# An attention and mixture-of-experts block on one core: in each sequence's fourth step the second projection moves ahead of the second pair's transposes, and VectorE makes their copy

## The chip, the cores and the metric

One core of a Trainium2 chip runs the whole program. The metric is the device time of one execution in microseconds (us), the median over repeated runs.

## The reference

32 sequences of 256 tokens, 128 features each, go through two layers; everything is float32.

```python
q, k, v = (einsum('bse,hed->bhsd', x, W) + b  for W, b in ((Wq, bq), (Wk, bk), (Wv, bv)))   # 16 heads of 64
attn = softmax(where(causal, q @ k.T / 8, -inf))
x = layernorm(x + concat_heads(attn @ v) @ Wo + bo)
xn = layernorm(x) * gamma + beta
w, idx = top_k(softmax(xn @ router_w.T / 1.5), 2)          # 8 experts, two per token
y = sum over the two experts of w * (silu(xn @ W1[e]) @ W2[e])     # 128 -> 512 -> 128
x = layernorm(x + y)
```

The change lies in the attention part alone.

## The kernel before

The program has one instruction stream for each engine, written out by hand; semaphores order them, and each engine takes its own instructions strictly in the order of its stream. TensorE does matmuls and transposes, ScalarE (`act`) the exponentials and copies out of PSUM, VectorE (`dve`) the row maxima, the scaling by the reciprocal sums and copies, GpSimd the residual, the first norm and the scatter of tokens into the experts' queues, SyncE the loads and stores.

First come 32 sequences, then the experts' steps, then the last norm. Each sequence `n` has four steps `q` = 0 to 3, numbered through as `d = 4 n + q`. A step handles four heads, as two pairs (`pair` 0 and 1), and the streams are software pipelined: in step `d` TensorE computes

- the scores of step `d` for both pairs (`scores`, L1259 and L1262), into `ps_s[:, pair]`, two PSUM banks for each pair;
- the q and k projections of step `d + 1` (`first_pair` and `second_pair`, both `qk_projection`, L1237), into `ps_a[:, pair]`;
- the transposes of the probabilities of step `d - 1` (`first_transposes` and `second_transposes`, L1280, six for a pair), back into `ps_s[:, pair]`, whose scores VectorE has by then read;
- in the steps 1 and 3 of a sequence the attention outputs of two earlier steps (L1272), and in each step one more piece: the values' projection, the output projection, a transpose of the next input or of the normed rows `z` (L1480, only in the fourth step).

Between them stand the copies out of PSUM. ScalarE's `evacuate_qk` (L662 for q, L663 for k) copies one pair's projections to `qk` and adds 1 to `qk_done`. The six transposes of a pair are copied to `pt` by one instruction of 128 x 768 elements: `first_pt` for pair 0 (adds to `pt_first_done`), `second_pt` for pair 1 (adds to `pt_second_done`). In steps 0 to 2 ScalarE makes the first (L721) and VectorE the second (L1057). In the fourth step of each sequence but the last they change places: VectorE makes the first (L1124), ScalarE the second (L755), between its two `evacuate_qk`.

The scores of the next step start with these two waits for each pair, at L1387 and L1389:

```python
pe.wait_ge(qk_done, d * 2 + pair + 1)
if d >= 2:
    pe.wait_ge((pt_first_done, pt_second_done)[pair], d - 1)
scores(pair)
```

After the scores of a sequence's first step come the values' projection of the sequence before (`second_half_of_v`, L1237 into `ps_b` and `ps_f`) and the next q and k projection. VectorE begins a step with the masked row maxima (L938, L942) as soon as the scores are there; ScalarE takes the exponentials from them (L673, L676); VectorE scales (`normalise`, L948 to L955) and then makes its `pt` copy. In the fourth step ScalarE, after the second `evacuate_qk`, also takes `xnt` from the transposes of `z` (L760) and copies attention outputs (`copy_outputs`, L706), in sequences 1 to 8 it rounds part of an expert's weights (L771).

Of the kernel before, what the change touches and what calls it, by code (L numbers as in the profile page):

```python
# [11 lines left out]
ACT = mybir.ActivationFunctionType  # L12
AX = mybir.AxisListType

P = 128
# [14 lines left out]
def postln_block(nc, x, wq, wk, wv, bq, bk, bv, wo, bo, gamma, beta, router_wt, w1, w2, out):  # L30
# [10 lines left out]
    LAST = SEQS * QUADS  # L41
# [16 lines left out]
    with ExitStack() as ctx:  # L58
# [60 lines left out]
        pt = sb("pt", [P, 2, 2, 2, 3 * P])  # L119
# [533 lines left out]
        def _(act):  # L653
# [69 lines left out]
            def step(n, q, d):  # L723
                if q == 1 and n in LATE:
                    router_exponentials(n)
                if q == 2 and n + 1 < SEQS:
                    round_input(n)
                if d < LAST:
                    for h in range(2):
                        exponentials(d, 0, h)  # L730
                if q == 0 and n in MID:
                    evacuate_second_v(n * 4, 1)
                if d == LAST - 1:
                    copy_outputs(d - 3)
                if d < LAST:
                    for h in range(2):
                        exponentials(d, 1, h)
                if d >= 3 and q in (1, 3) and d < LAST - 1:
                    copy_outputs(d - 3)
                if d == LAST - 1:  # L740
                    copy_outputs(d - 2)
                if d == LAST - 1:
                    first_pt(d)
                    act.wait_ge(zt_ready, n)
                    act.activation(xnt[:], ps_f[:, 0:S], ACT.Identity, scale=gamma_sb[:, 0:1],
                                   bias=beta_sb[:, 0:1]).then_inc(xnt_done, 1)
                if d + 1 < LAST:
                    evacuate_qk(d + 1, 0)
                if 1 <= d < LAST - 1 and q < 3:
                    first_pt(d)  # L750
                if q == 2 and n in MID:
                    copy_projection(n)
                if q == 3 and d < LAST - 1:
                    act.wait_ge(pt_second_ready, d)
                    act.activation(pt[:, (d - 1) % 2, 1], ps_s[:, 1, :, 0:3 * P], ACT.Copy).then_inc(pt_second_done, 1)  # L755
                if d + 1 < LAST:
                    evacuate_qk(d + 1, 1)
                if q == 3 and 1 <= n < SEQS - 1:
                    act.wait_ge(zt_ready, n)
                    act.activation(xnt[:], ps_b[:, 0:S], ACT.Identity, scale=gamma_sb[:, 0:1], bias=beta_sb[:, 0:1]  # L760
                                   ).then_inc(xnt_done, 1)
                if 3 <= d < LAST - 1 and q in (1, 3):
                    copy_outputs(d - 2)
                if q == 2 and n == SEQS - 1:
                    evacuate_second_v(n * 4 + 4, 1)
                if q == 3 and 1 <= n <= E:
                    e = n - 1
                    act.wait_ge(w1_loaded, 16)
                    if e >= 2:
                        act.wait_ge(w1_stored[e % 2], e // 2 * 16)  # L770
                    act.activation(w1_part[:, e % 2, 0].bitcast(F32R), w1_raw[:, e], ACT.Copy).then_inc(w1_hi_done, 1)  # L771
                if q == 0 and n < SEQS:
                    evacuate_second_v(n * 4 + 2, 0)
# [57 lines left out]
        def _(dve):  # L831
# [234 lines left out]
            def step(n, q, d):  # L1066
                if d < LAST:
                    dve.wait_ge(scores_ready, d * 2 + 1)
                    masked_maximum(d, 0, 0)
                    masked_maximum(d, 0, 1)  # L1070
                if q == 3 and n in MID:
                    variance(n)
                if d < LAST:
                    dve.wait_ge(scores_ready, d * 2 + 2)
                    masked_maximum(d, 1, 0)
                    masked_maximum(d, 1, 1)
                    if d == 0:
                        evacuate_first_v(1, 0)
                    if q == 0 and n in MID:
                        evacuate_first_v(n * 4 - 1, 1)  # L1080
                    if q == 1 and n in LATE:
                        reciprocals(d, 0)
                        find_top(n)
                        scale(d, 0, 0)
                        find_index(n)
                        scale(d, 0, 1)
                        find_gates(n)
                        reciprocals(d, 1)
                        find_chosen(n)
                        scale(d, 1, 0)  # L1090
                        find_any(n)
                        scale(d, 1, 1)
                    else:
                        normalise(d, 0)
                if q == 2 and n in LATE:
                    places(n)
                if q == 0 and n in LATE:
                    router_difference(n)
                if q == 2 and n + 1 < SEQS:
                    rest_of_xt(n + 2, (n + 1) % 2)  # L1100
                if q == 2 and n == SEQS - 1:
                    evacuate_first_v(n * 4 + 3, 1)
                if n in (SEQS - 3, SEQS - 2):
                    keep_counts(n, q)
                if n == 0 and q == 1:
                    dve.wait_ge(bo_ready, 1)
                    dve.tensor_tensor(bo_sb[:], ps_f[:, 0:D], bo_sb[:], ALU.add).then_inc(bo_done, 1)
                if d == 0:
                    rest_of_weights(1, 0)
                    rest_of_weights(1, 1)  # L1110
                if d == 1:
                    rest_of_weights(1, 2)
                if d == LAST - 1:
                    second_pt(d)
                if d < LAST and not (q == 1 and n in LATE):
                    normalise(d, 1)
                if q in (0, 2) and n >= 1:
                    second_pt(d)
                if q == 2 and n in MID:
                    residual(n)  # L1120
                    statistics(n)
                if q == 3 and d < LAST - 1:
                    dve.wait_ge(pt_first_ready, d)
                    dve.tensor_copy(pt[:, (d - 1) % 2, 0], ps_s[:, 0, :, 0:3 * P]).then_inc(pt_first_done, 1)  # L1124
                elif 1 <= d < LAST - 1 and (q == 1 or n == 0):
                    second_pt(d)
                if SEQS - 2 <= n and d < LAST - 1:
                    first_table(d - (SEQS - 2) * QUADS)
                if q == 0 and n in MID:
                    evacuate_first_v(n * 4 + 1, 0)  # L1130
# [102 lines left out]
        def _(pe):  # L1233
# [143 lines left out]
            def step(n, q, d):  # L1377
# [3 lines left out]
                def second_transposes():  # L1381
                    pe.wait_ge(max_done, min(d * 4 + 4, LAST * 4))
                    pe.wait_ge(probs_done, d * 2)
                    transpose_probs((d - 1) % 2, 1).then_inc(pt_second_ready, 1)
# [74 lines left out]
                if q == 3:  # L1459
                    if n == SEQS - 1:  # L1460
                        pe.wait_ge(v_second_done, n * 2 + 2)
                    else:
                        pe.wait_ge(xt_lo_done, n + 2)
                    outputs(d - 3)
                    if n == 0:
                        pe.wait_ge(bo_done, 1)
                    else:
                        pe.wait_ge(res_done, n)
                    outputs(d - 2)
                    if n < SEQS - 1:  # L1470
                        first_pair()
                    first_transposes(d)
                    second_transposes()
                    if n < SEQS - 1:
                        second_pair()
                    if 1 <= n < SEQS - 1:
                        pe.wait_ge(z_done, n)
                        pe.wait_ge(ot_done, d - 2)
                        for i in range(TILES):
                            ins = pe.transpose(ps_b[:, i * P:(i + 1) * P], z[:, (n - 1) % 2, i, 0:D], ident[:])  # L1480
                        ins.then_inc(zt_ready, 1)
                    if n == SEQS - 1:
                        pe.wait_ge(z_done, n)
                        pe.wait_ge(ot_done, LAST - 2)
                        for i in range(TILES):
                            ins = pe.transpose(ps_f[:, i * P:(i + 1) * P], z[:, (n - 1) % 2, i, 0:D], ident[:])
                        ins.then_inc(zt_ready, 1)
                        transpose_x(0)
# [148 lines left out]
```

## Time and profile before

| | |
|---|---|
| median of 3 runs | 1349.51 us (1348.79 to 1351.08) |
| the profiled execution's own time | 1345.27 us |
| its span, first to last instruction | 1343.5 us |
| granted TensorE clock, mean | 0.989 of full speed |
| 32 sequences end, experts' steps begin | near 990 us |

The profile records one execution. Times in it are in us from the span's start. Busy time is the time that an engine's instructions cover; matmuls are pipelined and their ends are modelled, so neighbouring ones overlap in the rows and a short stall of TensorE can lie hidden under a modelled end. Then the distance between two starts tells more than the idle time that a row names. `PE` is TensorE's matmuls, `DVE` VectorE, `ACT` ScalarE.

### The profile page before, as it was taken

Reading aid. Unit: us, or ns where it says so; the run is one execution under the profiler, and the core shown is the slowest. Engines: PE = TensorE matmul, PEld = TensorE weight load, DVE = VectorE, ACT = ScalarE, POOL = GpSimd, SP = SyncE. Lnnn points to the kernel's source line nnn. Section 1 sums busy time; section 2 is a strip of 40 time slices with the busy share of each in tenths; the row PEclk is TensorE's granted clock in tenths of the full one; section 3 lists DMA queues with packets and bytes.
Section 4 is the critical chain, followed back from the end, with each engine's and each line's share of the span. In section 5 each row is a group of like instructions: output and inputs, shape, how many; then the busy total and the mean of one; then the engine's idle time right before and its main releaser. Section 6 shows DMA issues by size and latency. Waiting matters only on the chain.

```text
span 1343.5 us, 36474 instructions
## 1 busy us (share of the span) xinstructions
PE 1285.7 (96%) x11106; PEld 1134.2 (84%) x11106; DVE 1094.6 (81%) x5169; ACT 1094.7 (81%) x3513; POOL 751.5 (56%) x1333
## 2 busy tenths in 40 slices
PE   7999999999999999999999999999997898899987
PEld 6888888888888888888888888888886888888883
DVE  7888888888888888888888888888975776777747
ACT  7999999998898998989889899898874566666637
POOL 2346666565565656556556566655665655545535
PEclk9999999999999999999999999999997899999999
DMA  5000001000000000000000000000334566666639
GB/s 203 6 21 29 29 34 37 30 29 29 14 14 14 13 14 18 22 14 14 14 14 13 14 13 14 18 22 14 140 112 139 182 201 194 203 198 194 196 109 335
DMA packets 58865, 98.21 MB, mean 73 GB/s; under 512 B 9377, under 2 KB 36132, under 8 KB 58417
## 3 DMA queue, kind: packets, MB, share of 16 engines
q1 hardware_dynamic: 49024, 78.67, 18.7%
q0 software_dynamic: 8640, 17.13, 3.7%
q8 instruction: 93, 1.52, 0.5%
q14 instruction: 100, 0.81, 0.2%
q10 hardware_dynamic: 1008, 0.08, 0.1%
HBM read 65.85 MB, written 30.91 MB: 72 GB/s over the span
## 4 chain that ended last, share of the span: by engine, by line
PE 82%; ACT 5%; issue 4%; DVE 4%; another core or an unknown queue 3%; POOL 1%; DMA 1%; SPq 0%; ACTq 0%; POOLq 0%; DVEq 0%
PE ps_a L1237 14%; PE ps_s L1280 12%; PE ps_s L1259 11%; PE ps_f L1315 7%; PE ps_b L1272 7%; PE ps_f L1272 6%; PE ps_s L1237 6%; PE ps_s L1262 4%; PE ps_b L1237 4%; PE ps_b L1529 3%; PE ps_f L1237 3%; PE ps_s L1594 2%; DVE f_y L1188 2%; PE ps_a L1529 2%
## 5 line engine op out<-in xcount | busy, mean ns | idle before, releaser
L673 ACT ACTIVATE f_y<-f_y,neg_max 128x256 f32<-128x256 f32 x512 | 256.5, 501 | 46.0 <-DVE neg_max L938 42.8
L938 DVE CUSTOM_DVE_ANT_0 f_y<-ps_s,mask 128x256 f32<-128x256 f32 x512 | 214.7, 419 | 62.1 <-PE ps_s L1262 61.8
L582 POOL TENSOR_TENSOR ot_lo<-f_y,ot_hi 128x512 fp32r<-128x512 f32 x128 | 164.8, 1287 | 116.1 <-PE ps_s L1262 110.8
L638 POOL DMA_INDIRECT y_tok<-f_y,m_dest x142 | 143.6, 1011 | 136.9 <-DVE m_dest L1143 97.2
L954 DVE TENSOR_SCALAR f_y<-f_y,inv_sums 128x256 f32<-128x256 f32 x512 | 195.1, 381 | 7.0
L676 ACT ACTIVATE f_y<-f_y,neg_max 128x128 f32<-128x128 f32 x512 | 200.1, 391 | 0.0
L1280 PE MATMUL ps_s<-ident,f_y 128*128 128x128 f32 x1536 | 195.3, 273 | 0.8 <-DVE f_y L955 0.8
L1259 PE MATMUL ps_s<-qk 64*128 64x256 f32 x1024 | 176.4, 421 | 6.0 <-ACT pt L721 3.1
L1280 PEld LDWEIGHTS ps_s<-ident,f_y 128*128 128x128 f32 x1536 | 171.8, 141 | 5.8 <-DVE f_y L955 0.9
L1237 PE MATMUL ps_a<-xt_hi,wqkv_hi 128*128 128x256 f32 x512 | 161.9, 316 | 0.0
L955 DVE TENSOR_SCALAR f_y<-f_y,inv_sums 128x128 f32<-128x128 f32 x512 | 161.4, 315 | 0.0
L1237 PE MATMUL ps_s<-m_xhi,m_w 128*128 128x256 f32 x568 | 127.6, 301 | 29.5 <-DVE f_y L1188 26.0
L552 POOL DMA_INDIRECT queue<-z,slot_now x128 | 128.3, 1002 | 35.9 <-issue 26.7
L942 DVE CUSTOM_DVE_ANT_0 f_y<-ps_s,mask 128x128 f32<-128x128 f32 x512 | 146.7, 287 | 0.0
L1188 DVE SCALAR_TENSOR_TENSOR f_y<-f_y,ps_s 128x512 f32<-128x512 f32 x142 | 93.6, 684 | 63.9 <-ACT f_y L808 32.6
L1237 PE MATMUL ps_a<-xt_hi,wqkv_lo 128*128 128x256 f32 x512 | 143.8, 281 | 0.0
L1237 PE MATMUL ps_a<-xt_lo,wqkv_hi 128*128 128x256 f32 x512 | 143.1, 279 | 0.0
L662 ACT ACTIVATE qk<-ps_a,bq_sb 128x256 f32<-128x256 f32 x256 | 119.2, 465 | 21.3 <-PE ps_a L1237 21.3
L808 ACT ACTIVATE f_y<-ps_s 128x512 f32<-128x512 f32 x142 | 79.9, 590 | 63.4 <-remote 34.3
L1237 PEld LDWEIGHTS ps_s<-m_xhi,m_w 128*128 128x128 f32 x568 | 96.7, 195 | 38.3 <-issue 18.5
L663 ACT ACTIVATE qk<-ps_a,bk_sb 128x256 f32<-128x256 f32 x256 | 119.4, 466 | 0.0
L577 POOL CAST ot_hi<-f_y 128x512 fp32r<-128x512 f32 x128 | 78.4, 613 | 62.9 <-ACT f_y L706 62.9
(233 smaller groups left out, 3620.8 us busy)
## 6 DMA issues: line engine op xcount, KB each, us to landing
m_w<-w_split SPq DMA_DIRECT2D x71, 512.0 KB
m_x<-queue SPq DMA_DIRECT2D x71, 133.0 KB
f_y<-y_tok SPq DMA_DIRECT2D x32, 256.0 KB, 6.7
queue<-empty SPq DMA_DIRECT2D x8, 532.0 KB
x_raw<-in_x SPq DMA_DIRECT2D x32, 128.0 KB
w_split<-f_y SPq DMA_DIRECT2D x8, 512.0 KB, 2.6
out_x<-f_y SPq DMA_DIRECT2D x16, 256.0 KB, 6.7
y_tok<-f_y,m_dest POOLq DMA_INDIRECT x142
```

The costliest lines, as they stand in the source:

```text
L582: pool.tensor_tensor(ot_lo[:, first:first + 2, :], ot[:, s % 2], ot_hi[:, first:first + 2, :].bitcast(F32), ALU.subtract).then_inc(ot_lo_d ...
L638: pool.indirect_dma_start(y_tok, bass.IndirectOffsetOnAxis(ap=m_dest[:, j % (2 * YBUFS), i:i + 1], axis=0), m_y[:, j % YBUFS, i, :], None, ...
L673: act.activation(row[:, 0:2 * P], row[:, 0:2 * P], ACT.Exp, scale=-1.0, bias=neg_max[:, pair, h, 0:1], accum_out=sums[:, d % 2, pair, h, 0:1])
L676: act.activation(row[:, 2 * P:3 * P], row[:, 2 * P:3 * P], ACT.Exp, scale=-1.0, bias=neg_max[:, pair, h, 1:2], accum_out=sums[:, d % 2, pa ...
L938: dve.tensor_tensor_reduce(out=row[:, 0:2 * P], in0=ps_s[:, pair, h, 0:2 * P], in1=mask[:].rearrange("p a b -> p (a b)"), scale=-1.0, scal ...
L942: dve.tensor_tensor_reduce(out=row[:, 2 * P:3 * P], in0=ps_s[:, pair, h, 2 * P:3 * P], in1=mask[:, 1, :], scale=-1.0, scalar=-MASKED, op0= ...
L954: dve.tensor_scalar(row[:, 0:2 * P], row[:, 0:2 * P], inv_sums[:, d % 2, pair, h, 0:1], None, ALU.mult)
L955: ins = dve.tensor_scalar(row[:, 2 * P:3 * P], row[:, 2 * P:3 * P], inv_sums[:, d % 2, pair, h, 1:2], None, ALU.mult)
L1237: ins = pe.matmul(dst, lhs, rhs, start=(i == 0), stop=(i == len(terms) - 1))
L1259: pe.matmul(ps_s[:, pair, h, 0:2 * P], qk[r, pair, 0, P:2 * P], qk[r, pair, 1, :], start=True, stop=True)
L1272: ins = pe.matmul(dst_bank[r, cols], v[:, k, c * P + h * DH:c * P + (h + 1) * DH], pt[:, s % 2, pair, h, src], start=(k == 0), stop=(k == ...
L1280: ins = pe.transpose(ps_s[:, pair, h, dst:dst + P], probs[:, buf, pair, h, src:src + P], ident[:])
```

## The change

In a sequence's fourth step TensorE computes `second_pair` ahead of `second_transposes` instead of behind them. ScalarE no longer copies the second pair's transposes there; it goes from the first `evacuate_qk` straight to the second. VectorE copies them, right behind its copy of the first pair's, with the function `second_pt` that it uses in the other steps. The last sequence's fourth step has neither projection nor these copies; 31 fourth steps change. No semaphore, buffer or wait value is changed.

```diff
@@ ScalarE, step(n, q, d)
                 if q == 2 and n in MID:
                     copy_projection(n)
-                if q == 3 and d < LAST - 1:
-                    act.wait_ge(pt_second_ready, d)
-                    act.activation(pt[:, (d - 1) % 2, 1], ps_s[:, 1, :, 0:3 * P], ACT.Copy).then_inc(pt_second_done, 1)
                 if d + 1 < LAST:
                     evacuate_qk(d + 1, 1)
@@ VectorE, step(n, q, d)
                 if q == 3 and d < LAST - 1:
                     dve.wait_ge(pt_first_ready, d)
                     dve.tensor_copy(pt[:, (d - 1) % 2, 0], ps_s[:, 0, :, 0:3 * P]).then_inc(pt_first_done, 1)
+                    second_pt(d)
                 elif 1 <= d < LAST - 1 and (q == 1 or n == 0):
                     second_pt(d)
@@ TensorE, step(n, q, d), q == 3
                     first_transposes(d)
-                    second_transposes()
                     if n < SEQS - 1:
                         second_pair()
+                    second_transposes()
                     if 1 <= n < SEQS - 1:
                         pe.wait_ge(z_done, n)
```

## Rows read from the trace of the kernel before

**Rows 1.** The page's part 1: busy us, share of the span, instructions.

```profile
PE 1285.7 (96%) x11106; PEld 1134.2 (84%) x11106; DVE 1094.6 (81%) x5169; ACT 1094.7 (81%) x3513; POOL 751.5 (56%) x1333
```

**Rows 2.** Busy time in one sequence's stretch; its heading names the columns.

```profile
core 0: us, PE busy (x) PEld busy (x) DVE busy (x) ACT busy (x) POOL busy (x), PEclk, DMA share, GB/s
618.25:648.80 30.54, 30.54 (x276) 26.68 (x276) 26.67 (x133) 27.47 (x95) 17.76 (x35) 1.00 0.05 15
```

**Rows 3.** TensorE's waits: tile and line, releaser, us in total, times, longest.

```profile
PE ps_s L1259 <- ACT qk L663: 2.2, 2, 1.8
```

**Rows 4.** TensorE in order of time, second step: start, length, instruction, count.

```profile
626.04 0.70 PE L1259 MATMUL ps_s<-qk 64*128 64x256 f32 x4
...
626.79 0.60 PE L1259 MATMUL ps_s<-qk 64*128 64x256 f32 x4
...
627.54 0.65 PE L1272 MATMUL ps_b<-pt,f_y 128*64 128x256 f32 x4
```

**Rows 5.** TensorE in order of time, from a fourth step into the next first.

```profile
615.92 1.47 PE L1280 MATMUL ps_s<-ident,f_y 128*128 128x128 f32 x12
617.15 0.36 PE L1237 MATMUL ps_a<-xt_hi,wqkv_hi 128*128 128x256 f32 x1
...
617.94 0.38 PE L1480 MATMUL ps_b<-ident,z 128*128 128x128 f32 x2
618.25 0.70 PE L1259 MATMUL ps_s<-qk 64*128 64x256 f32 x4
...
619.04 0.70 PE L1259 MATMUL ps_s<-qk 64*128 64x256 f32 x4
...
619.89 0.50 PE L1237 MATMUL ps_b<-wqkv_hi,xt_hi 128*128 128x512 f32 x1
```

**Rows 6.** ScalarE in order of time, the same stretch.

```profile
617.43 0.81 ACT L755 ACTIVATE pt<-ps_s 128x768 f32<-128x768 f32 x1 [0.45 <-PE ps_s L1280]
618.14 0.47 ACT L662 ACTIVATE qk<-ps_a,bq_sb 128x256 f32<-128x256 f32 x1
618.52 0.47 ACT L663 ACTIVATE qk<-ps_a,bk_sb 128x256 f32<-128x256 f32 x1
...
619.80 0.53 ACT L673 ACTIVATE f_y<-f_y,neg_max 128x256 f32<-128x256 f32 x1
```

**Rows 7.** VectorE in order of time, the same stretch.

```profile
616.95 0.95 DVE L1124 COPY pt<-ps_s 128x768 f32<-128x768 f32 x1
619.23 0.42 DVE L938 CUSTOM_DVE_ANT_0 f_y<-ps_s,mask 128x256 f32<-128x256 f32 x1 [1.33 <-PE ps_s L1262]
```

**Rows 8.** TensorE and VectorE, first step: six transposes, next matmul, their copy.

```profile
624.59 0.82 PE L1280 MATMUL ps_s<-ident,f_y 128*128 128x128 f32 x6
625.16 0.48 PE L1237 MATMUL ps_f<-wqkv_hi,xt_hi 128*128 128x512 f32 x1
...
625.45 0.96 DVE L1057 COPY pt<-ps_s 128x768 f32<-128x768 f32 x1 [0.24 <-PE ps_s L1280]
```

**Rows 9.** VectorE and TensorE, the first of the 31 joins.

```profile
37.45 0.94 DVE L1124 COPY pt<-ps_s 128x768 f32<-128x768 f32 x1
...
38.54 0.70 PE L1259 MATMUL ps_s<-qk 64*128 64x256 f32 x4 [0.35 <-DVE pt L1124]
...
39.27 0.41 PE L1259 MATMUL ps_s<-qk 64*128 64x256 f32 x2
```

**Rows 10.** VectorE and TensorE, the last of the 31 joins.

```profile
953.71 0.95 DVE L1124 COPY pt<-ps_s 128x768 f32<-128x768 f32 x1
954.57 0.55 DVE L871 TENSOR_TENSOR t_past<-t_cum,step_no 128x392 f32<-128x392 f32 x1
...
954.80 0.70 PE L1259 MATMUL ps_s<-qk 64*128 64x256 f32 x4 [0.42 <-DVE pt L1124]
...
955.53 0.41 PE L1259 MATMUL ps_s<-qk 64*128 64x256 f32 x2
```

**Rows 11.** All copies of these lines: duration in ns, shortest/median/longest; first and last start.

```profile
L755 ACT ACTIVATE pt<-ps_s x31: 794/810/814, 37.5 to 953.6; 128x768 f32<-128x768 f32 x31
...
L1057 DVE COPY pt<-ps_s x97: 943/950/958, 24.1 to 990.9; 128x768 f32<-128x768 f32 x97
...
L1124 DVE COPY pt<-ps_s x31: 945/950/952, 37.5 to 953.7; 128x768 f32<-128x768 f32 x31
```

## The prediction

> **What bounds the kernel now.** I read the page's busy shares first, then one sequence's stretch, then the waits, then the instructions in order of time, engine by engine. The shares give TensorE 96%, VectorE and ScalarE 81% each [rows 1]. One sequence (from the first scores of its first step to those of the next sequence) takes 30.54 us, with TensorE's records covering all of it and the granted clock at 1.00 [rows 2]; I found the same spacing, 30.54 or 30.56, from the fourth to the thirtieth of the 32 sequences. So inside a sequence TensorE's own queue sets the time, and an edit counts only where it makes TensorE start something sooner or later.
>
> The list of waits hardly shows such places, because a matmul's modelled end covers the short ones: under the scores (L1259) it puts only 2.2 us, in two cases, on ScalarE's copy of q and k [rows 3]. They show when two identical pieces of TensorE work are laid side by side. In the second step of a sequence nothing is late: the second scores start at 626.79, 0.75 after the first, and the work after them starts 0.75 later, 1.50 in all [rows 4]. At the start of the sequence (618.25) the first scores are followed by the second at 619.04, 0.79 later, and by the values' projection at 619.89, 0.85 after that: 1.64 [rows 5]. The pair loses 0.13 to 0.14 (0.126 by the unrounded starts), and the reason is in ScalarE's rows: L663, the last copy of the second projection, runs 618.52 to 618.99, and the second scores start 0.05 after its end [rows 6]. The first scores wait for nothing: their copy L1124 on VectorE ends at 617.90, 0.35 before [rows 7]. So at this point of every sequence, the join of a fourth step and the next first step, the path is second projection, ScalarE's two copies, second scores. The change touches this join, 31 times.
>
> **Part 1: the projection ahead of the second transposes.** No matmul is added. Before: six projection matmuls, twelve transposes, six projections, two transposes of z. After: six, six, six, six, two. Twelve transposes take 1.23 up to the next projection (615.92 to 617.15 [rows 5]); six ahead of a projection take 0.57 (624.59 to 625.16 [rows 8]), so spacing is 0.11 each and the last overlaps the next work by 0.08. The number of changes between projections and transposes is also the same, so the two transposes of z still start at 617.94 and the first scores at 618.25. Were one 0.08 overlap gained or lost, that is 0.08 x 31 = 2.5 us either way; I take 0.
>
> The second projection starts at 615.92 + 0.57 = 616.49 in place of 617.15. ScalarE starts its copy 0.99 after such a start (617.15 to 618.14), so at 617.48, where it is free: it used to stand idle 0.45 before 617.43 [rows 6]. Both copies are done 0.85 later, at 618.33 rather than 618.99. The wait on them is gone. That alone would give the pair its 1.50: 0.126 x 29 = 3.7 us gained (in the first and last of the 31 joins the second scores follow the first after 0.73 and do not wait for ScalarE [rows 9, 10]).
>
> **Part 2: what is late next.** The second scores also wait for the copy of the second pair's transposes, because they overwrite the same banks. Before, ScalarE made it at 617.43 to 618.24, 0.80 ahead of need [rows 6]. After, three things move it. The six transposes now end just in front of z's: the last starts 617.94 - 0.11 = 617.83 and its record ends 0.27 later, 618.10. VectorE starts such a copy 0.04 after that end where it stood waiting (record 624.59 + 0.82 = 625.41, copy 625.45 [rows 8]), so at 618.14; its first copy ends at 617.90 and so does not hold it up. It needs 0.95 (median of 97, 0.943 to 0.958), where ScalarE needed 0.81 [rows 11]: end 619.09. TensorE then starts its scores 0.15 after the end of a copy by VectorE (37.45 + 0.94 = 38.39 to 38.54 [rows 9]; 953.71 + 0.95 = 954.66 to 954.80 [rows 10]). This lag is longer than the 0.05 behind L663; I take 0.15, since it is the same wait on the same line, and keep 0.05 as the lower end. The second scores start at 619.24, against 619.04. Their length behind a wait stays about 0.85. Each regular join is 0.20 longer (0.10 with the short lag).
>
> The wait holds TensorE's queue alone: behind it stand the second scores, then the values' projection, then the next step. What those wait for comes earlier than now (ScalarE's L760 and its output copy move up by some 0.5), so no second delay joins in. Nor is there slack that takes the 0.20 back: the two other pairs per sequence that wait on ScalarE's q and k copies are timed from TensorE's own earlier work and shift with it.
>
> **What hides the rest.** ScalarE loses 0.81 per sequence; its first exponential of the next step now starts at 619.80 behind its output copies [rows 6] and could start some 0.1 earlier, worth nothing, since no late TensorE instruction depends on it. VectorE gains 0.95 in a gap it has: idle 1.33 up to 619.23 [rows 7], where it would be busy until 619.09. That leaves 0.14; past it the row maxima would slip, with another 0.24 of VectorE idle before its next pt copy [rows 8]. SyncE, GpSimd and their queues get no instruction and no new order.
>
> **First and last join.** In the first there is no z; the first copy ends at 38.39 and the second may start 0.09 before that, as L871 does behind L1124 (954.57 against 954.66 [rows 10]): 38.30 + 0.95 + 0.15 = 39.40, against 39.27 [rows 9]: 0.13. In the last, 954.57 + 0.95 + 0.15 = 955.67 against 955.53: 0.14. There L871 (0.55) and the maxima behind it slip some 0.2, inside that step's slack.
>
> **Sum.** 29 x 0.20 + 0.13 + 0.14 = 6.1 us. The profiled execution took 1345.27 (span 1343.5), so 1351.4 in its terms. It lies 4.2 under the median of the timed runs, 1349.51; the difference added there gives 1355.6, 0.45% slower.
>
> A rule that speaks against the engine chosen: ScalarE's copy out of PSUM took 0.81 and VectorE's 0.95, 0.14 apart [rows 11]. The Trainium skill (Perfetto Trace Analysis, "Optimizing Scalar/DVE Operations") puts the fixed access overhead on PSUM at about 125 ns for VectorE and 51 ns for ScalarE, and profiled latency at about twice that. By its plain difference, 0.07, each join would cost 0.13 and the sum be some 4 us, an estimate from that page; doubled it is 0.15, which the trace bears out, so the rows stand.
>
> **Rivals.**
> *Gain:* the qk wait goes and the new copy is in time. Each of 29 joins falls to 1.50: 3.7 us, so 1345.8. It needs the copy's end by 619.01 - 0.15 = 618.86, 0.23 sooner than my rows give; none of 128 VectorE copies took under 0.94 [rows 11]. For it: the qk wait really is the only one now. Chance 0.06.
> *No change:* to stay within 0.2% (2.7 us, about what a measurement can tell here) a join may cost at most 0.087. That needs the short lag and a little more, such as an overlap gained in the reordering. At the short lag alone it is 31 x 0.10 = 3.1, 1352.6. Chance 0.08 for within 0.2%.
> *More than forecast:* VectorE's chain becomes late as well. If the copy ends after 619.23 the maxima, the exponentials and the next pt copy slip; beyond 0.14 + 0.24 = 0.38 of lateness TensorE's next pair waits again. A copy that late would itself put the join at about 0.6, over 18 us in all, 1368. Against it: VectorE starts and copy lengths are regular to 0.02. Chance 0.04.
> *Forecast:* a join costs 0.10 to 0.27, that is 1352.6 to 1358: 0.82.
>
> Slower then has 0.86, within 0.2% 0.08, faster 0.06. The range runs from the short lag less about 1 us by which runs of one kernel differ, 1351.6, to 1358.0, the sum with one more 0.08 lost per join.
>
> **What would show it.** Right: the second scores of each first step start about 1.0 after the first ones in place of 0.79, 0.15 behind a second VectorE copy of 0.95 that begins some 0.25 after the first copy's end; ScalarE's L663 ends 0.7 before; a sequence takes 30.75. Wrong: the second scores 0.76 behind the first (gain), the first scores later than 0.31 behind z's transposes (the reorder costs TensorE), or VectorE's first maximum waiting no more for the scores (its chain is the bound).

## The result, and the profile after

The changed kernel is slower: median 1354.04 us of 10 runs, against 1348.90 of 11 runs of the kernel before; the ratio is 1.0039 (95% interval 1.0025 to 1.0052), that is 3.4 to 7.0 us. Measured once more on another chip it was 1.0049 (1.0035 to 1.0063). Forecast were 1355.6 and +6.1 us.

The same sequence's stretch as in [rows 2], now 30.77 long in place of 30.54; TensorE's records leave 0.07 of it uncovered:

```profile
core 0: us, PE busy (x) PEld busy (x) DVE busy (x) ACT busy (x) POOL busy (x), PEclk, DMA share, GB/s
622.63:653.40 30.77, 30.70 (x276) 26.74 (x276) 27.64 (x135) 27.10 (x94) 17.80 (x35) 1.00 0.05 15
```

TensorE in order of time through the join that answers to [rows 5]; the scores are now L1257, the projections L1235, the transposes L1278:

```profile
620.29 0.82 PE L1278 MATMUL ps_s<-ident,f_y 128*128 128x128 f32 x6
620.87 0.36 PE L1235 MATMUL ps_a<-xt_hi,wqkv_hi 128*128 128x256 f32 x1
...
621.66 0.82 PE L1278 MATMUL ps_s<-ident,f_y 128*128 128x128 f32 x6
622.32 0.38 PE L1478 MATMUL ps_b<-ident,z 128*128 128x128 f32 x2
622.63 0.70 PE L1257 MATMUL ps_s<-qk 64*128 64x256 f32 x4
...
623.62 0.70 PE L1257 MATMUL ps_s<-qk 64*128 64x256 f32 x4
...
624.47 0.50 PE L1235 MATMUL ps_b<-wqkv_hi,xt_hi 128*128 128x512 f32 x1
```

ScalarE in the same stretch, to be read beside [rows 6]:

```profile
621.86 0.48 ACT L662 ACTIVATE qk<-ps_a,bq_sb 128x256 f32<-128x256 f32 x1 [0.50 <-PE ps_a L1235]
622.24 0.47 ACT L663 ACTIVATE qk<-ps_a,bk_sb 128x256 f32<-128x256 f32 x1
...
624.07 0.51 ACT L673 ACTIVATE f_y<-f_y,neg_max 128x256 f32<-128x256 f32 x1 [0.28 <-DVE neg_max L935]
```

VectorE, beside [rows 7]; L1054 is the copy that it took over:

```profile
621.32 0.95 DVE L1121 COPY pt<-ps_s 128x768 f32<-128x768 f32 x1
622.51 0.96 DVE L1054 COPY pt<-ps_s 128x768 f32<-128x768 f32 x1 [0.24 <-PE ps_s L1278]
623.60 0.42 DVE L935 CUSTOM_DVE_ANT_0 f_y<-ps_s,mask 128x256 f32<-128x256 f32 x1
```

The reader is to see three things. From the first transposes (620.29) to the first scores (622.63) it takes 2.34, before 2.33 [rows 5]: the reorder costs TensorE nothing. ScalarE's last copy of q and k ends at 622.71, 0.91 before the second scores, where it used to end 0.05 before them. And VectorE, idle 0.24 until the transposes are there, copies from 622.51 to 623.47; the second scores start 0.15 after that, 0.99 behind the first in place of 0.78. The next work follows after 0.85, as before. All 29 regular joins (the 31 without the first and the last) read alike, 0.991 to 0.995.

### The profile page after: what moved, and what is told of

Read it like the earlier page. It is cut to its first block, busy times and chain, and to the rows that moved or that the text cites. A ratio compares the mean times of both kernels' runs of the same rounds, so it can differ in the third digit from the quotient of the medians.

```text
span 1354.0 us, 36474 instructions
## 1 busy us (share of the span) xinstructions
PE 1290.9 (95%) x11106; PEld 1135.4 (84%) x11106; DVE 1126.3 (83%) x5200; ACT 1083.2 (80%) x3482; POOL 751.8 (56%) x1333
## 4 chain that ended last, share of the span: by engine, by line
PE 82%; ACT 5%; issue 4%; another core or an unknown queue 4%; DVE 3%; DMA 1%; POOL 0%; SPq 0%; ACTq 0%; POOLq 0%; DVEq 0%
PE ps_a L1235 14%; PE ps_s L1278 12%; PE ps_s L1257 11%; PE ps_f L1313 7%; PE ps_b L1270 7%; PE ps_f L1270 6%; PE ps_s L1235 5%; PE ps_s L1260 4%; PE ps_b L1235 4%; PE ps_f L1235 3%; PE ps_b L1527 3%; PE ps_s L1592 2%; PE ps_a L1527 2%; DVE f_y L1186 2%
## 5 line engine op out<-in xcount | busy, mean ns | idle before, releaser
L935 DVE CUSTOM_DVE_ANT_0 f_y<-ps_s,mask 128x256 f32<-128x256 f32 x512 | 214.8, 420 | 25.6 <-PE ps_s L1260 21.6
L1278 PE MATMUL ps_s<-ident,f_y 128*128 128x128 f32 x1536 | 200.4, 273 | 0.8 <-DVE f_y L952 0.8
L1257 PE MATMUL ps_s<-qk 64*128 64x256 f32 x1024 | 176.5, 420 | 7.8 <-ACT pt L721 2.8
L1278 PEld LDWEIGHTS ps_s<-ident,f_y 128*128 128x128 f32 x1536 | 172.4, 141 | 5.9 <-DVE f_y L952 0.9
L1235 PE MATMUL ps_a<-xt_hi,wqkv_hi 128*128 128x256 f32 x512 | 161.9, 316 | 0.4 <-DVE wqkv_lo L836 0.4
L1235 PE MATMUL ps_s<-m_xhi,m_w 128*128 128x256 f32 x568 | 127.8, 301 | 33.3 <-DVE f_y L1186 26.3
L662 ACT ACTIVATE qk<-ps_a,bq_sb 128x256 f32<-128x256 f32 x256 | 119.2, 466 | 36.8 <-PE ps_a L1235 36.8
L1235 PE MATMUL ps_a<-xt_hi,wqkv_lo 128*128 128x256 f32 x512 | 143.7, 281 | 0.0
L1235 PE MATMUL ps_a<-xt_lo,wqkv_hi 128*128 128x256 f32 x512 | 143.2, 280 | 0.0
L1054 DVE COPY pt<-ps_s 128x768 f32<-128x768 f32 x128 | 121.8, 951 | 16.0 <-PE ps_s L1278 15.9
L1235 PEld LDWEIGHTS ps_s<-m_xhi,m_w 128*128 128x128 f32 x568 | 96.4, 194 | 43.3 <-issue 22.3
L663 ACT ACTIVATE qk<-ps_a,bk_sb 128x256 f32<-128x256 f32 x256 | 119.2, 466 | 0.0
```

What stands on the lines that cost most here:

```text
L935: dve.tensor_tensor_reduce(out=row[:, 0:2 * P], in0=ps_s[:, pair, h, 0:2 * P], in1=mask[:].rearrange("p a b -> p (a b)"), scale=-1.0, scal ...
L1235: ins = pe.matmul(dst, lhs, rhs, start=(i == 0), stop=(i == len(terms) - 1))
L1257: pe.matmul(ps_s[:, pair, h, 0:2 * P], qk[r, pair, 0, P:2 * P], qk[r, pair, 1, :], start=True, stop=True)
L1278: ins = pe.transpose(ps_s[:, pair, h, dst:dst + P], probs[:, buf, pair, h, src:src + P], ident[:])
```

## The experiments

Theory A: a join is as long as the latest of three things, the scores themselves (0.757), the copies of q and k, and the second pair's `pt` copy. Rival B: VectorE's extra load is what costs. Rival C: TensorE's new order is.

The table has the distance from a join's first to its second scores and a sequence's length (medians from the fourth to the thirtieth sequence by the traces), and the timed ratio to the kernel before on the same chip; where the ratio is missing the kernel was profiled and not timed against the one before.

| kernel | join | sequence | ratio (95%) |
|---|---|---|---|
| before | 0.781 | 30.555 | |
| changed | 0.993 | 30.760 | 1.0039 (1.0025 to 1.0052) |
| copy alone | 0.781 | 30.555 | 1.0013 (0.9995 to 1.0031) |
| order alone | 0.918 | 30.713 | 1.0018 (0.9994 to 1.0043) |
| engines swapped | 0.993 | 30.760 | 1.0045 (1.0026 to 1.0064) |
| copy in halves | 0.757 | 30.477 | 0.9985 (0.9959 to 1.0012) |
| changed, waits swapped | 0.901 | 30.680 | |
| before, waits swapped | 0.873 | 30.651 | |
| halves, waits swapped | 0.757 | 30.438 | 1.0000 (0.9986 to 1.0014) |
| the same, second run | 0.757 | 30.433 | 0.9976 (0.9965 to 0.9987) |
| halves in two steps | 0.757 | 30.286 | 0.9968 (0.9951 to 0.9985) |
| the same, second run | 0.757 | 30.293 | 0.9965 (0.9954 to 0.9977) |
| before, against itself | 0.781 | 30.555 | 0.9990 (0.9979 to 1.0001) |
| changed, second run | 0.993 | 30.760 | 1.0049 (1.0035 to 1.0063) |

### The copy alone

```diff
 # against the changed kernel: TensorE's order of before
                     first_transposes(d)
+                    second_transposes()
                     if n < SEQS - 1:
                         second_pair()
-                    second_transposes()
```

> Only the copy's engine is changed: VectorE makes the second copy of the fourth step, TensorE's order stays as before. Theory A (the join of two sequences is as long as the latest of three: scores that wait for nothing, 0.76; ScalarE's q and k copies plus 0.05; the second pt copy plus 0.15): the twelve transposes are done 0.7 earlier than in the changed kernel, so the copy ends near 0.52 behind the first scores and is in time; the q and k copies decide as before. Join 0.78, a sequence 30.55, the time that of before within 1 us. Rival B (a VectorE with 0.95 us more in each sequence is itself what costs): a sequence 30.7 to 30.8 and about +5 us, as in the changed kernel. Rival C (TensorE's new order of projections and transposes is what costs): as A.

VectorE, ScalarE and TensorE at the join:

```profile
616.61 0.95 DVE L1121 COPY pt<-ps_s 128x768 f32<-128x768 f32 x1
...
617.48 0.95 DVE L1054 COPY pt<-ps_s 128x768 f32<-128x768 f32 x1
...
617.91 0.70 PE L1257 MATMUL ps_s<-qk 64*128 64x256 f32 x4
...
618.17 0.47 ACT L663 ACTIVATE qk<-ps_a,bk_sb 128x256 f32<-128x256 f32 x1
...
618.69 0.70 PE L1257 MATMUL ps_s<-qk 64*128 64x256 f32 x4
```

VectorE carries the same load as in the changed kernel, yet the join is 0.78: its second copy starts right behind the first, ends at 618.43, and L663, ending at 618.64, decides as before. Rival B falls for the 29 regular joins: the load costs nothing while the copy is in time. In the first and the last join it does cost: there VectorE's first copy ends so late that the second, right behind it, ends late with either order, and the join is 0.865 here as in the changed kernel (0.728 before).

### The order alone

```diff
 # against the changed kernel: ScalarE makes the second copy, VectorE only the first
                     evacuate_qk(d + 1, 1)
+                if q == 3 and d < LAST - 1:
+                    act.wait_ge(pt_second_ready, d)
+                    act.activation(pt[:, (d - 1) % 2, 1], ps_s[:, 1, :, 0:3 * P], ACT.Copy).then_inc(pt_second_done, 1)
```

> Only TensorE's order is changed: ScalarE still makes the second copy, now behind its second copy of q and k so that these are not held up. Theory A: the transposes are ready 0.11 before the first scores, ScalarE is free about then, 0.81 for its copy and 0.15 of lag: join 0.93 to 0.96, a sequence 30.70 to 30.73, +4 to +5 us, a little less than the changed kernel. Rival B: VectorE is loaded as before, so no cost, 30.55 or less. Rival C: join about as in the changed kernel even where the copy ends in time, +6 us; told from A by the lag between the copy's end and the second scores.

ScalarE and TensorE at the join:

```profile
620.68 0.47 ACT L663 ACTIVATE qk<-ps_a,bk_sb 128x256 f32<-128x256 f32 x1
...
621.03 0.81 ACT L757 ACTIVATE pt<-ps_s 128x768 f32<-128x768 f32 x1
...
621.07 0.70 PE L1259 MATMUL ps_s<-qk 64*128 64x256 f32 x4
...
621.99 0.70 PE L1259 MATMUL ps_s<-qk 64*128 64x256 f32 x4
```

The copy ends at 621.84, the second scores start 0.15 later. So the join is 0.918, a little under what was expected, since ScalarE starts 0.12 before the end of L663. Of the 0.21 that the change costs, 0.14 are there with ScalarE too: the transposes are ready late, and ScalarE, busy with L663, starts 0.07 later than VectorE did. With VectorE it is 0.07 more, since its copy is 0.14 longer and starts 0.07 sooner. The timed ratio alone would not tell this from no change.

### The engines swapped

```diff
 # against the changed kernel: ScalarE copies the first pair in the fourth step too
-                if 1 <= d < LAST - 1 and q < 3:
+                if 1 <= d < LAST - 1:
                     first_pt(d)
```

VectorE's first copy is left out there and `second_pt` stays.

> TensorE's order of the changed kernel, but ScalarE makes the first copy and VectorE only the second, as in the other three steps. Theory A: the second copy still starts when the transposes are ready, 0.11 before the first scores, and still takes 0.95: join 0.99, a sequence 30.76, +6 us against before, the same as the changed kernel. Rival B: VectorE's load is that of the kernel before, so 30.55 and no cost. Rival C: 0.99, as A.

VectorE and TensorE at the join:

```profile
621.95 0.96 DVE L1054 COPY pt<-ps_s 128x768 f32<-128x768 f32 x1 [1.11 <-PE ps_s L1276]
622.06 0.70 PE L1255 MATMUL ps_s<-qk 64*128 64x256 f32 x4
...
623.06 0.70 PE L1255 MATMUL ps_s<-qk 64*128 64x256 f32 x4
```

VectorE now stands idle 1.11 before the copy, and the regular joins get no better: 0.993 to the thousandth. The copy's start is set by the transposes, not by what VectorE does before it.

### The copy in halves

```diff
 # against the changed kernel; transpose_probs adds 1 to pt_half_ready behind the first head
-                    second_pt(d)
+                    dve.wait_ge(pt_half_ready, n + 1)
+                    dve.tensor_copy(pt[:, (d - 1) % 2, 1, 0], ps_s[:, 1, 0, 0:3 * P])
+                    dve.wait_ge(pt_second_ready, d)
+                    dve.tensor_copy(pt[:, (d - 1) % 2, 1, 1], ps_s[:, 1, 1, 0:3 * P]).then_inc(pt_second_done, 1)
```

> The changed kernel, but VectorE copies the second pair's transposes in two halves of 384 elements: the first head's as soon as its three transposes are done, then the second's. Theory A: from the copies of 512 (0.685) and 768 elements (0.95) a half takes some 0.55; the first starts as the first pair's copy ends, 0.44 before the first scores, the second ends 0.59 behind them, 0.15 of lag gives 0.74, just ahead of the 0.76 at which the scores come anyway. So no wait is left: join 0.76, the pair of scores 1.51, a sequence 30.42, some 4 us faster than before (1345). If a half takes 0.60 or more the join is 0.80 to 0.90 and the gain is gone. Rival B: VectorE has one instruction more, so as slow as the changed kernel or slower. Rival C: the new order stays, so a sequence stays at 30.76.

VectorE, ScalarE and TensorE at the join:

```profile
617.06 0.55 DVE L1124 COPY pt<-ps_s 128x384 f32<-128x384 f32 x1
617.10 0.47 ACT L664 ACTIVATE qk<-ps_a,bk_sb 128x256 f32<-128x256 f32 x1
...
617.49 0.70 PE L1261 MATMUL ps_s<-qk 64*128 64x256 f32 x4
617.52 0.55 DVE L1126 COPY pt<-ps_s 128x384 f32<-128x384 f32 x1
...
618.25 0.68 PE L1261 MATMUL ps_s<-qk 64*128 64x256 f32 x4
...
619.07 0.50 PE L1239 MATMUL ps_b<-wqkv_hi,xt_hi 128*128 128x512 f32 x1
```

With the new order kept and one instruction more on VectorE than in the changed kernel the join falls to 0.757, that of scores which wait for nothing: rival C falls, and B again. One point was missed: the next work stands 0.83 behind the second scores, not the 0.75 of [rows 4], so a sequence gains 0.08 and not 0.13 (30.477, not 30.42). The copy ends at 618.07, only 0.18 before the scores. The Trainium skill (Perfetto Trace Analysis, "Optimizing Scalar/DVE Operations") says that breaking up instructions may let work finish sooner where VectorE or ScalarE is not saturated but causes bubbles on another engine; this run agrees, 0.24 of the join is gone, on a VectorE that is busy 83% of the changed kernel's span.

### The waits swapped

The lag of 0.15 behind a `pt` copy and 0.05 behind a q and k copy decided half of the forecast's range, and the run with the order alone had already shown 0.15 behind ScalarE's `pt` copy as well. Two kernels asked what sets it.

```diff
 # in the changed kernel and in the one before, ahead of the second scores of each first step
-                    pe.wait_ge(qk_done, d * 2 + pair + 1)
                     pe.wait_ge((pt_first_done, pt_second_done)[pair], d - 1)
+                    pe.wait_ge(qk_done, d * 2 + pair + 1)
```

> The changed kernel with the two waits ahead of the second scores of each first step in the other order: first the pt copy, then q and k. Theory A with a lag that belongs to the place of the wait in the stream (0.15 for the one that stands apart, 0.05 for the one that the first weight load carries): if the order decides which of the two stands apart, the pt wait now has the short lag, join 0.90 in place of 0.99, a sequence 30.67. If the lag belongs to the semaphore's writer (a pt copy, whoever makes it), join 0.99 and 30.76 as in the changed kernel.

> The kernel before, with the two waits ahead of the second scores of each first step swapped, so that q and k come last. If the place of a wait sets its lag, the wait on ScalarE's q and k copies, which is the late one here, now has 0.15 in place of 0.05: join 0.87 in place of 0.78, a sequence 30.65. If the writer sets it: 0.78 and 30.55 as before.

The changed kernel with swapped waits, VectorE and TensorE:

```profile
620.81 0.96 DVE L1054 COPY pt<-ps_s 128x768 f32<-128x768 f32 x1 [0.23 <-PE ps_s L1278]
...
620.92 0.70 PE L1257 MATMUL ps_s<-qk 64*128 64x256 f32 x4
...
621.82 0.70 PE L1257 MATMUL ps_s<-qk 64*128 64x256 f32 x4
```

The kernel before with swapped waits, TensorE and ScalarE:

```profile
620.32 0.70 PE L1259 MATMUL ps_s<-qk 64*128 64x256 f32 x4
620.58 0.47 ACT L663 ACTIVATE qk<-ps_a,bk_sb 128x256 f32<-128x256 f32 x1
...
621.19 0.70 PE L1259 MATMUL ps_s<-qk 64*128 64x256 f32 x4
```

Behind the same copies the lags have changed places: 0.05 after the `pt` copy (621.77 to 621.82), 0.14 after L663 (621.05 to 621.19). The wait written first has the short lag, whoever releases it.

The traces also hold the wait itself. Only the line of the wait written second has an instruction of its own among TensorE's weight loads (`PEld`), an `EVENT_SEMAPHORE` of 51 ns. In the changed kernel it is L1387, the `pt` wait, and nothing is on the line of the q and k wait. With swapped waits it is L1391, the q and k wait, in the 31 joins:

```profile
L1387 PEldq EVENT_SEMAPHORE  x252: 51/51/51, 24.5 to 985.9; - x126
```

```profile
L1391 PEldq EVENT_SEMAPHORE  x31: 51/51/51, 38.8 to 958.7; - x31
```

The weight loads of the second scores, first in the changed kernel, then with swapped waits:

```profile
623.59 0.33 PEld L1257 LDWEIGHTS ps_s<-qk 64*128 64x128 f32 x4 [0.23 <-issue]
```

```profile
621.82 0.30 PEld L1257 LDWEIGHTS ps_s<-qk 64*128 64x128 f32 x4 [0.17 <-DVE pt L1054]
```

In the changed kernel the copy ends at 623.47, the separate instruction runs from 623.51 to 623.56, the first weight load starts at 623.59 and the matmul at 623.62. With swapped waits the first weight load and the matmul both start at 621.82, 0.05 behind the copy. The Trainium skill (Perfetto Trace Analysis, "Identifying Dependency Chains") says that instructions which wait for several engines may get separate semaphore instructions in front of them; the trace agrees, and the wait that stands apart costs 0.09 more from release to matmul. Over 29 joins this order of two lines is worth 2.3 to 2.8 us.

### Halves with swapped waits, and the same in two steps

First, in the kernel with halves, the waits of the join's second scores swapped as above. Then the second step of each sequence is treated alike:

```diff
 # q == 1, TensorE; VectorE there copies in halves too, and the waits of the third step's second scores are swapped
                     first_transposes(d)
-                    second_transposes()
                     second_pair()
+                    second_transposes(True)
                     if n < SEQS - 1:
                         next_input(n)
```

Both were measured twice, the second time on another chip, beside the kernel before against itself and the changed kernel. The expectations stand in this order: halves with swapped waits, the same in two steps, each of the two once more, the kernel before, the changed kernel.

> The kernel with the copy in halves, and the waits ahead of the second scores of each first step swapped. With the halves the second scores came at 0.757, as if they waited for nothing, but the next work stood 0.83 behind them, not 0.75: the wait was over only 0.13 before the scores and, I take it, the weight loads behind it came late. If the lag belongs to the wait's place, the loads can now be prepared 0.1 sooner: 0.757 and 0.75, a sequence 30.40 to 30.43, 4 to 5 us faster than before. If it belongs to the semaphore's writer or the place does not change: 0.83 again and 30.48, 2 to 3 us faster than before.

> The same as the kernel with halves and swapped waits, and the second step of each sequence treated alike: second projection ahead of the second transposes, their copy in halves on VectorE, waits swapped ahead of the second scores of the third step. Theory A: that join also loses its wait on ScalarE's q and k copies (0.78 and 0.85 become 0.757 and 0.75 to 0.83): a sequence 30.28 to 30.40, 5 to 9 us faster than before (ratio 0.993 to 0.996). Rival B: VectorE gets two instructions more per sequence and is late somewhere else: no faster than before, 30.55 or more. Rival C: the order costs, 30.7 or more.

> The kernel with the copy in halves and the waits swapped once more, since its sequences were 0.117 shorter (29 times: 3.4 us) while its timed ratio was 1.000 (0.9986 to 1.0014). Theory A: ratio 0.9965 to 0.9985. Rival: 1.000 again, and the stretch behind the last scores 3 us longer than in the kernel before on this chip.

> The kernel that treats two steps of each sequence so, once more: sequences 0.27 shorter, 7.8 us in 29. Theory A: ratio 0.993 to 0.9955. Rival: 0.997 as the first time or nearer to 1, and the stretch behind the last scores longer by what is missing.

> The kernel before, against itself, on one chip with the next three. Theory A (what the sequences gain or lose reaches the end): ratio 1.000 within its interval, a sequence 30.55; the stretch from the last scores to the end shows by how much the experts' steps differ between executions of one program. Rival (the experts' steps give back what the sequences gain, since they wait for something that does not move): that stretch is shorter here than in the kernels with faster sequences by about what those gain, 3 to 8 us.

> The changed kernel on the same chip. Theory A: sequences 30.76, +6 us in all, ratio 1.003 to 1.006, the stretch behind the last scores as long as before within the scatter of executions. Rival: that stretch shorter by some 6 us and the ratio near 1.000.

The kernel with halves and swapped waits (first run), VectorE and TensorE; behind it one sequence of the kernel with two such steps (second run):

```profile
617.04 0.55 DVE L1126 COPY pt<-ps_s 128x384 f32<-128x384 f32 x1
...
617.77 0.60 PE L1261 MATMUL ps_s<-qk 64*128 64x256 f32 x4
...
618.52 0.50 PE L1239 MATMUL ps_b<-wqkv_hi,xt_hi 128*128 128x512 f32 x1
```

```profile
613.51:643.80 30.29, 30.29 (x277) 26.49 (x276) 27.66 (x137) 26.94 (x94) 17.86 (x35) 1.00 0.05 15
```

The copy ends as soon before the scores as with the halves alone, and now the next work follows after 0.75: with the short lag nothing is left of the wait. The weight loads of the second scores show where the 0.08 went. First with the halves alone, second scores at 618.25, next work at 619.07:

```profile
618.19 0.33 PEld L1261 LDWEIGHTS ps_s<-qk 64*128 64x128 f32 x4
618.51 0.44 PEld L1264 LDWEIGHTS ps_s<-qk 64*128 64x128 f32 x4
```

Then with swapped waits, second scores at 617.77, next work at 618.52:

```profile
617.66 0.31 PEld L1261 LDWEIGHTS ps_s<-qk 64*128 64x128 f32 x4
617.99 0.41 PEld L1264 LDWEIGHTS ps_s<-qk 64*128 64x128 f32 x4
```

Behind the separate wait the loads start 0.06 ahead of the scores in place of 0.11, the next ones 0.26 behind them in place of 0.22, and the work behind comes 0.83 after them in place of 0.75.

Two steps done so take 0.26 to 0.27 off a sequence, while VectorE's busy time rises from 26.67 to 27.66. This version beats both kernels: 0.9968 and 0.9965 in two measurements.

In the total the picture is rougher. From the first join's first scores to the last scores of all, the version with halves and swapped waits takes 938.8 us in both profiles, the kernel before 941.8 and 942.0. That is 3.0 to 3.2 less, a ratio of 0.9977; measured were 1.0000 on one chip and 0.9976 on another, where the kernel before against itself gave 0.9990. The two-step version takes 935.1 and 935.4, 6.6 or 6.7 less. Its shorter sequences alone would give 7.7, but in the first and the last join the second scores stand 0.84 behind the first (0.73 before), and the last sequence takes 26.3 from its first to its last scores (before 25.5 and 25.6). Measured were 4.3 and 4.8 (2.0 to 6.6 and 3.1 to 6.3), and both ratios miss what was expected (0.993 to 0.996, then 0.993 to 0.9955). The stretch behind the last scores, whose instructions no version changes, was 362.6 and 366.2 us in the first two profiles, 366.4 to 368.5 in four on a second chip, 372.1 to 380.0 in four on a third and 377.3 to 380.0 in four on the last: before 377.6, changed 379.4, halves 377.3, two steps 380.0. Single profiles that scatter so cannot say whether the two-step version loses the missing 2 us there or in the measurement; that stays open. For the changed kernel nothing is missing: it takes 6.5 and 6.8 more up to the last scores, inside both measured intervals (3.4 to 7.0 and 4.8 to 8.6).

## Why the prediction was right

**The reorder costs TensorE nothing: right.** From the first transposes to those of z it takes 2.03 (620.29 to 622.32), before 2.02, and the first scores follow 0.31 behind in both.

**The wait on the copies of q and k goes: right.** L663 ends 0.07 behind the first scores; forecast was 0.08 (618.33 against 618.25). One reading under it had luck: the 0.99 from the projection's start to L662 came from a row in which ScalarE went to L662 straight from L755 [rows 6], so that row could not tell which of the two set it. The run has ScalarE idle 0.50 before L662 and shows 0.99 again (620.87 to 621.86).

**The second `pt` copy is late next: right, place and size.** Forecast for its end was 0.84 behind the first scores, measured 0.846; for the join 0.99, measured 0.993. Copy alone and engines swapped show that in the regular joins neither the engine's load nor its earlier copy has a part in it; halves show that a copy that ends 0.26 sooner takes the whole cost away.

**The lag of 0.15: right, the reason too narrow.** It was taken because the wait stands on the same line. The runs show that its place behind another wait sets it, where it becomes an instruction of its own, not the releasing engine or the kind of copy.

**First and last join: mis-sized.** Forecast were 0.13 and 0.14. The rows of the first, VectorE and TensorE, to be read beside [rows 9]:

```profile
38.68 0.94 DVE L1054 COPY pt<-ps_s 128x768 f32<-128x768 f32 x1
...
38.90 0.70 PE L1257 MATMUL ps_s<-qk 64*128 64x256 f32 x4 [0.36 <-ACT qk L663]
...
39.77 0.70 PE L1257 MATMUL ps_s<-qk 64*128 64x256 f32 x4
...
40.62 0.50 PE L1235 MATMUL ps_b<-wqkv_hi,xt_hi 128*128 128x512 f32 x1
```

The second scores are 0.137 later in both, as forecast. But there the next work used to follow after 0.78, and behind a wait it follows after 0.85: 0.21 in each, like the others. The sum is then 31 x 0.21 = 6.5 us instead of 6.1. From the first join's first scores to the last one's, a stretch with 30 of the 31 joins, it is 922.66 against 916.26: 6.4.

**Slack on VectorE: right.** Its first maximum starts at 623.60, 0.13 behind the copy's end. Its row notes no wait, but it stands 0.97 behind the first scores in both kernels, so the scores set it and not the copy. ScalarE's exponentials then wait 0.28 for it, and still start some 0.1 sooner behind the first scores than before (1.44, from [rows 6] 1.55). Neither reaches TensorE.

**The profiled execution** is 10.5 longer in its span (1354.0 against 1343.5), the medians only 5.1. Up to the last scores it is 6.9; 0.36 of that arose before the first join, a point that lies anywhere from 37.96 to 39.75 in these profiles, whatever the kernel. The other 3.6 lie in the experts' steps and within their scatter given above.

Of the rivals, "gain" named the right condition: end of the copy 0.23 sooner. The halves met it and brought the gain, 0.08 of the 0.126 at first and 0.12 with the waits swapped.

## What to carry to other kernels

Where one engine sets the pace, lay two equal pieces of its work side by side and compare the distances between starts: a wait of 0.1 us that no row names shows there, and it counts once for each pass. A wait that two producers feed is only as good as the later one, so when one producer is moved forward, work out the other's end to the hundredth before calling the wait gone. Where two waits stand ahead of one instruction, write the one that ends last first: here that was 0.09 us of each join. And where the late piece is one long copy, starting it on the first half of its input may do what moving it to another engine does not.

## What the runs showed of the hardware that was not expected

Of two waits ahead of the same TensorE instruction, the one written second cost 0.14 to 0.15 us from the release to the first matmul, the one written first 0.05. The second was a recorded instruction of its own, an `EVENT_SEMAPHORE` of 51 ns; nothing was recorded on the line of the first. Swapping them moved a join from 0.993 to 0.901 in one kernel and from 0.781 to 0.873 in another.

A wait that is over in time can still cost: with the halves the copy ended 0.18 before the scores had to start and did not delay them, yet the work behind them came 0.08 late, until the waits were swapped. The weight loads behind that wait started 0.06 ahead of the scores, after the swap 0.11.

VectorE copied 384 elements a partition out of PSUM in 0.55 and 768 in 0.95, so two halves, overlapping by 0.08, cost it 0.07 more than the whole.
